# Moving one activation load ahead of the c stores and stack loads in a transformer kernel's DMA queue

**Profile.** How to read it: one execution, slowest core, us unless ns; L and a number is a source line. 1 busy time by engine, 2 the same in 40 slices (tenths; PEclk the granted TensorE clock), 3 DMA queues, 4 the chain that set the end, 5 groups by cost and what they waited for, 6 DMA issues and landing times. The chain is left out here.

```text
span 7093.3 us, 117505 instructions
## 1 busy us (share of the span) xinstructions
PE 5777.9 (81%) x44861; PEld 3241.2 (46%) x44861; DVE 3976.1 (56%) x9254; ACT 3915.4 (55%) x5640; POOL 2072.5 (29%) x1606
## 2 busy tenths in 40 slices
PE   0378888888888888888888889888888888988699
PEld 0234444444444454444444445444444444544466
DVE  7455655555555565555555556555555555655244
ACT  0166666666666666666566666666666666666110
POOL 3213323233322332323332333232333233322200
PEclk9899999999999999999999999999999999999776
DMA  3533222333343322333343332232343333222101
GB/s 115 117 68 61 50 50 54 61 67 75 67 76 61 65 46 48 62 68 67 67 81 62 61 58 49 50 72 61 67 82 66 62 61 58 48 50 46 33 28 31
DMA packets 277549, 438.16 MB, mean 62 GB/s; under 512 B 125725, under 2 KB 150245, under 8 KB 276885
## 3 DMA queue, kind: packets, MB, share of 16 engines
q1 hardware_dynamic: 273941, 424.61, 29.8%
q0 software_dynamic: 3072, 6.30, 0.3%
HBM read 289.49 MB, written 139.02 MB: 60 GB/s over the span
## 5 line engine op out<-in xcount | busy, mean ns | idle before, releaser
L965 ACT ACTIVATE la_prob<-la_score 120x720 f32<-120x720 f32 x4608 | 3254.8, 771 | 1447.1 <-PE la_score L680 1432.8
L1088 DVE TENSOR_REDUCE la_neg_max<-la_job 120x1 f32<-120x360 f32 (+1 forms) x4608 | 2236.3, 524 | 1272.3 <-PE la_job L680 1253.0
L680 PE MATMUL la_out<-la_prob,la_v_aug 120*32 120x360 f32 (+1 forms) x18432 | 1694.1, 486 | 0.6 <-ACT la_prob L965 0.6
L680 PE MATMUL la_job<-la_k_stack,la_q_stack 48*120 48x360 f32 x4608 | 1131.6, 396 | 133.2 <-DVE la_hid L1021 41.3
L680 PEld LDWEIGHTS la_job<-la_k_stack,la_q_stack 48*120 48x120 f32 x4608 | 544.7, 182 | 997.2 <-issue 696.0
L680 PE MATMUL la_score<-la_q_stack,la_k_stack 50*120 50x360 f32 x4608 | 731.2, 369 | 183.7 <-ACT la_prob L965 183.5
L680 PE MATMUL la_score<-la_c_stack,la_d_stack 48*120 48x360 f32 x4608 | 747.2, 384 | 79.1 <-ACT la_prob L965 76.5
L680 PEld LDWEIGHTS la_out<-la_prob,la_v_aug 120*32 120x32 f32 (+1 forms) x18432 | 490.6, 111 | 663.5 <-issue 525.8
L1274 POOL TENSOR_TENSOR la_part<-la_opT,la_part 96x1440 fp32r<-96x1440 f32 x96 | 313.1, 3261 | 1131.6 <-DVE la_part L1030 1131.6
L680 PEld LDWEIGHTS la_score<-la_q_stack,la_k_stack 50*120 50x120 f32 x4608 | 406.7, 180 | 399.2 <-ACT la_prob L965 339.0
L680 PEld LDWEIGHTS la_score<-la_c_stack,la_d_stack 48*120 48x120 f32 x4608 | 442.9, 185 | 210.8 <-ACT la_prob L965 132.4
(11 more groups left out here) (171 smaller groups left out, 5871.4 us busy)
## 6 DMA issues: line engine op xcount, KB each, us to landing
parts_scratch<-la_part SPq DMA_DIRECT2D x192, 540.0 KB, 4.8
la_q_stack<-parts_scratch SPq DMA_DIRECT2D x576, 90.0 KB, 3.2
la_k_stack<-parts_scratch SPq DMA_DIRECT2D x576, 90.0 KB, 4.0
la_c_stack<-parts_scratch SPq DMA_DIRECT2D x576, 90.0 KB, 4.6
la_d_stack<-parts_scratch SPq DMA_DIRECT2D x576, 90.0 KB, 5.4
la_c_tok<-state_scratch SPq DMA_DIRECT2D x64, 270.0 KB, 8.4
la_resid<-state_scratch SPq DMA_DIRECT2D x32, 540.0 KB, 10.7
state_scratch<-la_x SPq DMA_DIRECT2D x32, 540.0 KB, 7.0
```

The lines of the kernel that those rows point to most:

```text
L680: return nc.tensor.matmul(out, a, b, start=start, stop=stop)
L965: nc.scalar.activation(prob[:, at % 3, 2 * pair:2 * pair + 2, :], score_ps[0:P, 2 * pair:2 * pair + 2, 0:HALF], ACT.Exp, scale=-1.0 if at ...
L1088: nc.vector.tensor_reduce(neg_max[:, g, half, col:col + 1], keys, AX.XY, ALU.max, negate=True).then_inc(bank_free[bank], 1)
```

**Old kernel.**

| | before |
|---|---|
| time, median of 3 | 7073.68 us (7071.46 to 7089.87) |
| profiled execution, time and span | 7095.06 us, 7093.3 us |
| TensorE busy (PE) | 5777.9 us, 81% |
| VectorE busy (DVE) | 3976.1 us, 56% |
| ScalarE busy (ACT) | 3915.4 us, 55% |
| GpSimd busy (POOL) | 2072.5 us, 29% |
| granted TensorE clock, mean | 0.937 |
| DMA | 438.16 MB, mean 62 GB/s |

**Computes.**

```python
for i in range(L):                                   # L = 4
    q = heads(x @ Wq[i] + bq[i]);  k = heads(x @ Wk[i] + bk[i])
    v = heads(x @ Wv[i] + bv[i]);  c = heads(x @ Wc[i] + bc[i])
    cn = jnp.linalg.norm(c, axis=-1, keepdims=True)
    denom = cn * jnp.swapaxes(cn, -1, -2)
    s1 = 1.0 - jnp.einsum('bhld,bhrd->bhlr', c, c) / denom + eye
    s2 = jnp.einsum('bhld,bhrd->bhlr', q, k) * scale
    p = BETA * jax.nn.softmax(s1, axis=-1) + (1.0 - BETA) * jax.nn.softmax(s2, axis=-1)
    ctx = jnp.einsum('bhlr,bhrd->bhld', p, v).transpose(0, 2, 1, 3).reshape(B, S, D)
    attn_out = layer_norm(ctx @ Wo[i] + bo[i] + x, g1[i], b1[i])
    h = jax.nn.gelu(attn_out @ Wi[i] + bi[i], approximate=False)
    x = layer_norm(h @ Wo2[i] + bo2[i] + attn_out, g2[i], b2[i])
```

**Change tried.** Inside the loop over steps, the load of the input of step n+2 with its two waits moves from behind the stores of the parts of c and the loads of the stacks of c and d (36 transfers) to ahead of them. Nothing else differs.

```diff
                 if n + 1 < STEPS:
                     sp.wait_ge(scores_ready, n * STEP_UNITS + STEP_UNITS // 2 + 4 * 2 * T)
                     load_qk(1)
+                if n + 2 < STEPS:
+                    for i in range(4):
+                        freed(sp, "c", n + 1, i)
+                    if n + 2 >= B:
+                        sp.wait_ge(x_stored, 16 * (n + 2 - B + 1))
+                    load_input(n + 2)
+                if n + 1 < STEPS:
                     for g in range(GROUPS):
                         sp.wait_ge(c_loaded[g], 16 * N_STACK * (n + 1))
                     store_parts(1, 3 * n + 6)
                     sp.wait_ge(parts_stored, 16 * PARTS * (3 * n + 6))
                     for g in range(GROUPS):
                         load_c(g)
-                if n + 2 < STEPS:
-                    for i in range(4):
-                        freed(sp, "c", n + 1, i)
-                    if n + 2 >= B:
-                        sp.wait_ge(x_stored, 16 * (n + 2 - B + 1))
-                    load_input(n + 2)
                 if n:
                     for t in range(T):
                         freed(sp, "mlp", n - 1, t)
```

**After the run.** Faster: a run takes 5.1% less time than it did.

| | before | after |
|---|---|---|
| time, median | 7078.85 us (7071.46 to 7089.87, 4 runs) | 6713.12 us (6701.82 to 6749.63, 4 runs) |
| span of the profiled execution | 7093.3 us | 6719.4 us |
| TensorE busy | 5777.9 us, 81% | 5729.5 us, 85% |
| granted TensorE clock, mean | 0.937 | 0.960 |
| DMA | 438.16 MB, mean 62 GB/s | 438.16 MB, mean 65 GB/s |

The ratio is 0.9491, with a 95% interval of 0.9451 to 0.9531: 366 us less.

What follows compares the result with a forecast made beforehand. TensorE and ScalarE were taken to bind most of a step in turn, the queue its boundaries. 7074 - 369 (waits and clock) + 93 (stacks of c) + 10 (other loads) = about 6808 us, range 6740 to 6930.

Steps and rivals of the forecast that it cites:

- The wait and its end: At step boundaries TensorE waits 11.6 us for the input; issued some 24 us sooner, this goes in 30 steps.
- The clock behind the wait: At each boundary nine transposes take 2.06 us instead of 1.33 us: about 0.7 us per step lost.
- The price on the stacks of c: Stores of c behind the input: slide 4 us, slack 0.9 us, new wait 3.1 us per step, 93 us.
- The sum: Whole kernel: 7074 us less 369 us, plus 93 us and 10 us, gives about 6808 us.
- The 10 us set aside: Residual's load and result's store nearer their readers, weights' loads showing at three layer changes: some 10 us in all.
- The other side: Input and stores slow one another, stacks of c slide about 14 us: about 7095 us; chance of slower 0.03.

**Why the time fell further than predicted.**

**The main cause.** TensorE stood still for 11.7 us at each of 30 boundaries of steps until the input's load had landed, 350.4 us in all (554.3 us less the 203.9 us of the first two waits), because the load was issued behind 36 stack loads. With the load ahead of the stores and stack loads of c these waits are gone, TensorE's own work is 48 us shorter at a higher granted clock, 17 us of new waits for the stacks of c have come, and the kernel takes 6713 us where it took 7079 us. That this wait is the cause was shown by moving the same load: behind one group of stack loads it lands in time and the kernel takes 6733 us, not to be told from 6713 us; behind two of the three groups each wait is 5.0 us and the kernel takes 6873 us; in the old place each is 11.7 us and it takes 7079 us. And with a ninth of its bytes in the old place each wait is still 9.1 us and the kernel takes 7009 us: it was the place, more than the size.

On the queue the Trainium skill, in "DMA: Bandwidth & Descriptors", section "Queues, rings and completion order", says that each DMA engine consumes the descriptors of a ring in the order of the ring; the trace agrees, as 60 KB issued behind the stack loads still kept TensorE waiting 9.83 us at the boundary shown.

**The wait and its end: right.** The prediction took 11.6 us of wait per step and 30 steps, 349 us; it was 350.4 us. It held that the load's condition is met before the store of c is due, so that nothing new is waited for. The store was issued 1.7 us (median) behind the end of the last k stack load's issue both before and after, so the load's issue cost the store nothing, and the input was issued 23.2 us (median) ahead of its transposes.

**The clock behind the wait: right in kind, too small.** The prediction counted 0.7 us per step, 21 us in all, from nine transposes that took 2.06 us at the lower clock. The slow stretch reaches further. In the kernel before, the 12.5 us of standing and the 5.5 us behind them have a granted clock of 0.64 and 0.57, a mean of the two levels that is for the most part the lower one, 1.2 GHz (stretch, length, busy time and instructions of TensorE, its weight loads, VectorE, ScalarE and GpSimd, granted clock, DMA share, GB/s):

```profile
2464.00:2476.50 12.50, 0.23 (x4) 0.00 (x0) 0.90 (x2) 1.51 (x3) 0.41 (x1) 0.64 1.13 161
2476.50:2482.00 5.50, 5.40 (x33) 3.23 (x35) 1.50 (x3) 2.38 (x4) 2.64 (x1) 0.57 1.03 250
```

After the change the boundary shown runs at 1.00, 2.4 GHz, as do 24 of the 30 from 15 us ahead of the transposes to 8 us behind their start:

```profile
2346.00:2358.00 12.00, 10.71 (x99) 5.50 (x93) 7.32 (x17) 8.55 (x14) 0.50 (x1) 1.00 1.08 153
```

TensorE's busy time fell by 48 us for the same 44861 matrix products: 1.6 us per step, of which the prediction had 0.7. The transposes alone, before and after (total busy us, mean ns), gave 21.8 us, as counted; the other 27 us are in the work around them:

```profile
L697 PE MATMUL la_job<-la_ident,la_c_tok 120*128 120x120 f32 x288 | 65.9, 413 | 554.3 <-DMA la_c_tok<-state_scratch 554.3
...
L698 PE MATMUL la_job<-la_ident,la_c_tok 120*128 120x120 f32 x288 | 44.1, 293 | 203.9 <-DMA la_c_tok<-state_scratch 203.9
```

In the Trainium skill, "TensorE: Matmul & The Clock Gate", section "What's actually happening", the lower clock is the default and activity of the engine lifts it; the trace agrees, with 0.57 behind the standing and 1.00 where there is none.

**The price on the stacks of c: the step that failed.** The prediction said that 540 KB ahead of the stores slide the stacks of c by 4 us, that the slack is 0.9 us, and that a new wait of 3.1 us per step costs 93 us. Measured, the slide was 2.2 us (5.9 to 8.15 us from the store's issue to the first stack load), and the new wait 19.5 us in 15 waits over the whole kernel, where there had been 2.6 us: 0.6 us per step instead of 3.1. Two sizes were off. The 4 us came from taking the short rows of the input as slower than those of the stores, without a row that had them alone: the difference of two stretches gives 2.6 us for them, and the stores behind ran at 346 GB/s instead of 287 and gave 0.3 us back. And the slack was about 3 us instead of 0.9. The prediction let the last d load of group 0 take the 5.5 us that were the median of all 18 d loads of a step, most of which stand behind more of the queue than group 0 does. The six of group 0 alone, in the kernel before, 2451 to 2455 us (count, KB each, median us to landing):

```profile
la_d_stack<-parts_scratch SPq DMA_DIRECT2D x6, 90.0 KB, 3.7
```

With 3.7 us, group 0 is in 2.7 us ahead of its first tile at the boundary shown; by the landings on record it was 3.0 us (median of the steps, 1.9 to 4.5 us). A slide of 2.2 us fits into that. The waits that came are those of steps with a larger one: the time from the store's issue to the first stack load runs from 7.2 to 9.6 us after the change. With a copy of another 540 KB ahead of the stores the slide was 5.0 us in all, more than the slack, and the wait grew by 2.5 us per step.

**The sum.** The forecast had 266 us less, and the spans of the two profiles differ by 374 us (7093.3 and 6719.4 us), 108 us more. The wait for the stacks makes 93 - 17 = 76 us of these, the clock 48 - 21 = 27 us and the wait for the input 1 us. The 10 us set aside for the residual's, the result's and the weights' loads at changes of layer were hardly seen: for the weights' loads GpSimd waits 76.4 us in 3 waits where it was 74.1 us, and TensorE 1.9 us in 2 waits where it had none. What else TensorE waits for is 8 us longer in sum, these 1.9 us among it. So 76 + 27 + 1 + 10 - 8 = 106 of the 108 us are accounted for. The medians of the times differ by 366 us and not by 374 us, which is within what runs of one kernel differ by (6702 to 6750 us).

**The other side.** The forecast's way to no gain was that input and stores slow one another until the stacks slide by 14 us. Nothing of it was seen: even with 1080 KB ahead of the stores, the longest of 29 waits was 4.5 us.

**What to carry to other kernels.**

In a queue that is issued in program order, what is issued ahead of a transfer delays it (here 60 KB behind 36 stack loads kept TensorE waiting for 9.83 us): order the transfers by when their readers need them, and look for a transfer whose condition is met long before its turn. Price what is put ahead by the time that its bytes take in a busy queue, less the slack of what it delays; a median time to landing over many loads has the backlog of the late ones in it and made the slack of the first look smaller than it was (0.9 us instead of 3). A wait of the busiest engine costs its length and then some for the clock behind it, and removing its last microseconds can give as much as its first: going from waits of 11.7 to 5.0 us took 199 us of waiting out and gave 206 us, going from 5.0 us to none took 151 us out and gave 160 us.

**What the hardware showed that was not expected.**

A standstill of only 2.76 us, in the kernel with twice the bytes ahead of the stores, was followed by 5 us at a granted clock of 0.54, mostly the lower level of 1.2 GHz, and the kernel was 126 us slower for 75 us more of waiting. The price of the clock did not follow the length of the wait: with the input behind two groups of stack loads TensorE's busy time was 5749.5 us, 20 us above the changed kernel's for waits of 5.0 us each, and with twice the bytes it was 59 us above for waits of 3.2 us each; why was not tried. The 540 KB of the input in rows of 256 bytes took an estimated 2.6 us of the queue, the difference of the two stretches ahead of the stores (3.9 and 1.3 us), which would be some 210 GB/s; the stretches in which stack loads moved, alone or beside it, had 142 to 168 GB/s. The stores of c ran at 346 GB/s right behind the input and at 287 GB/s behind the stack loads; this too was not looked into.
